# A graph network on one core: the first projection spread over the edge preparation, relation one-hots made a batch ahead, and both lookup one-hots of the second attention loop on ScalarE

## The chip, the core and the metric
The kernel runs on one core of a Trainium2 chip. A core has TensorE (PE, with its weight loads PEld), VectorE (DVE), ScalarE (ACT), GpSimd (POOL), SyncE (SP) and 16 DMA engines. The metric is the device time of the whole kernel in microseconds (us), lower is better.

## The reference
Three graph layers over 6250 nodes of 256 features and 100000 edges, which come sorted by destination. The first two are a graph attention network, the third weighs each edge by relation:

```python
def _gat(x, src, dst, W, a_src, a_dst, b, heads, ch, concat):
    h = (x @ W).reshape(n, heads, ch)
    es = (h * a_src).sum(-1); ed = (h * a_dst).sum(-1)
    e = jax.nn.leaky_relu(es[src] + ed[dst], SLOPE)
    m = jax.ops.segment_max(e, dst, num_segments=n)
    w = jnp.exp(e - m[dst])
    den = jax.ops.segment_sum(w, dst, num_segments=n)
    out = jax.ops.segment_sum(h[src] * (w / den[dst])[:, :, None], dst, num_segments=n)
...
# relation layer
score = h[src] @ w_src + h[dst] @ w_dst + rel_emb[etype] @ w_rel
alpha = jnp.exp(jax.nn.leaky_relu(score))
agg = segment_sum((h[src] + rel_emb[etype]) @ weight_neighbor * alpha, dst)
node_repr = relu(agg) + where(in_deg > 0, h @ loop_weight, h @ evolve_loop_weight)
...
x = _layernorm(x + _L0_gnn_ref(x, edge_index, ...))   # gat with 4 heads, layer norm, relu, gat with 1 head
x = _layernorm(x + _L1_gnn_ref(x, ...))               # relation layer, 200 relations
```

## The kernel before
Nodes are cut into 49 blocks of 128 (`NB`), edges into 782 tiles of 128. A *step* is a pair of an edge tile and a node block that has edges in it; there are 832 of them (`STEPS`), in 52 *batches* of 16 (`U`, `TURNS`). The program is a row of stages; `phase()` puts a barrier and a clearing of the semaphores between two of them:

1. `edge_structure` loads the edges (`load_edges`, L193), skips a sort if they are in order (`order_edges`), and works out for every step its block, sources, destinations and relations (`lay_out_steps`, L401). In the last one VectorE and TensorE alternate: VectorE makes `begun` (L457), TensorE counts it (L521), VectorE makes `steptile` (L485), TensorE multiplies twice (L530, `dst_and_last` and then `packed`), VectorE takes the integer parts apart (L489 to L504), TensorE counts cuts (L537) and transposes 28 pieces (L544), which ScalarE copies (L554) and SyncE stores (L444).
2. `first_projection` (L626): per block of nodes two transposes (L594), a copy by VectorE (L676), two products with W1 and its attention vectors (L605), two copies by ScalarE (L703, L704) and a store (L707).
3. `gat_layer` (L821) with 4 heads, then an epilogue; `gat_layer` with 1 head (`C == 1`), then an epilogue.
4. `relation_layer` (L1630), then its epilogue.

In `gat_layer` GpSimd issues one indirect gather per step (L932) into a ring of 4 batches. In the body of batch `b` the next batch `m` is prepared alongside: ScalarE copies the gathered scores `es_of_batch` (L971) once all 16 gathers of `m` have landed; TensorE transposes them (L1218), VectorE runs scans over them (L1068 to L1096), forms exponents (L1118), and ScalarE the weights (L977). ScalarE weighs the 16 rows of `b` (L1006), TensorE sums each into its block with a one-hot (L1233, `hot` by VectorE, L1033), VectorE adds to `acc` (L1055). A destination's score is looked up by a wide one-hot `dhot` of 128x2048 (VectorE, L1064) and small products (L1189, `vals`). With one head the relation's score is looked up as well, by `ehot`, which ScalarE makes with an Abs and a Relu for each of two halves (L951, L958) out of `elow`, and products (L1201); in the kernel before this is done for batch `b`. Each engine's queue is written out by hand as functions of the position `u` in a batch, and each runs in order. The loads of `dlow`, `cut` and `elow` are on SyncE (L902, L906, L915).

In `relation_layer` the rows have only 16 slots; ScalarE hands out the next indices in halves (L774), makes each relation's one-hot (L1745, L1748) and the exponentials (L1753). At its start ScalarE zeroes one part of `acc` (L1737) and VectorE the other (L1797); VectorE then adds the identity to the loop weights (L1796) and copies two small products (L1828, L1830) before the first scores.

## Time and profile before
| what | us |
|---|---|
| median of 3 runs (lowest, highest) | 3794.55 (3793.53, 3796.44) |
| the profiled execution's own time | 3791.63 |
| its span | 3789.4 |
| busy: PE, DVE, ACT, POOL | 2784.3, 2761.9, 2523.6, 2427.1 |
| the costliest group: gathers at L932, 1664 of them | 1612.4 |
| gathers at L1727, 832 of them | 806.5 |
| sums at L1233, 3328 matmuls | 1385.5 |

Busy time is the time in which an engine has an instruction running. No engine passes 73% of the span, which tells little here, since the stages have different limits: a stage has to be looked at by itself, and in it the wait that ends last. The clock is the TensorE clock that was granted, 1.00 for full speed (2.4 GHz) and 0.50 for half; the mean over the run is 0.811.

### The profile page before, as it was taken

What the parts mean: (1) busy time and instruction counts of PE and PEld (TensorE: products, weight loads), DVE (VectorE), ACT (ScalarE), POOL (GpSimd) and SP (SyncE); (2) the same over time, 40 slices, a digit from 0 to 9 for tenths busy, and PEclk for the clock granted to TensorE, in tenths of its full rate; (3) what the DMA queues carried; (4) which work ended last, traced back from release to release, by engine and by line L of the source; (5) the groups of instructions that cost most, each with busy time, mean ns of one, the idle gap of its engine ahead of it and who ended that gap; (6) DMA issues with size and microseconds to landing.
All of it is one profiled execution on the core that took longest, in us unless ns stands there. A gap on an engine that the chain in (4) does not pass through costs nothing. (4 is left out here: it accounts for less than half of the span.)

```text
span 3789.4 us, 79488 instructions
## 1 busy us (share of the span) xinstructions
PE 2784.3 (73%) x12202; PEld 1716.8 (45%) x12203; DVE 2761.9 (73%) x9300; ACT 2523.6 (67%) x7616; POOL 2427.1 (64%) x2513
## 2 busy tenths in 40 slices
PE   4657677777776457778776777756888888888888
PEld 1534444444444335555454455554344444333357
DVE  3467777777777856767676777686888888888865
ACT  0257877877877547677676676746666666666643
POOL 0177777777777037777777777505777777777730
PEclk8867776777778776776778777757999999999999
DMA  0644444444444135555554555444445445455441
GB/s 20 205 130 130 134 134 131 134 135 130 134 134 126 42 116 154 156 159 149 157 160 148 161 160 149 125 131 140 140 142 145 138 143 145 139 143 144 138 136 68
DMA packets 236154, 512.05 MB, mean 135 GB/s; under 512 B 65687, under 2 KB 128229, under 8 KB 235957
## 3 DMA queue, kind: packets, MB, share of 16 engines
q0 software_dynamic: 119808, 329.87, 31.6%
q1 hardware_dynamic: 109093, 173.78, 14.0%
q10 hardware_dynamic: 7056, 6.53, 0.5%
q14 instruction: 165, 1.35, 0.1%
q8 instruction: 32, 0.52, 0.1%
HBM read 476.02 MB, written 33.95 MB: 135 GB/s over the span
## 5 line engine op out<-in xcount | busy, mean ns | idle before, releaser
L932 POOL DMA_INDIRECT ring<-h_rows,idx x1664 | 1612.4, 969 | 795.4 <-issue 374.5
L1233 PE MATMUL sum<-ring,hot 128*128 128x264 f32 (+1 forms) x3328 | 1385.5, 544 | 35.0 <-ACT ring L1006 8.4
L1006 ACT ACTIVATE ring<-ring 128x64 f32<-128x64 f32 (+1 forms) x4160 | 1182.7, 364 | 0.0
L1727 POOL DMA_INDIRECT rows<-x_rows,idx x832 | 806.5, 969 | 366.2 <-issue 194.1
L1055 DVE TENSOR_TENSOR acc<-acc,sum 128x264 f32 (+1 forms) x1664 | 704.4, 423 | 433.0 <-PE sum L1233 406.3
L1947 PE MATMUL sum<-rows,hot 128*128 128x458 f32 x1664 | 804.6, 597 | 161.3 <-DVE hot L1842 156.7
L1233 PEld LDWEIGHTS sum<-ring,hot 128*128 128x128 f32 x3328 | 746.0, 255 | 214.6 <-issue 57.1
L1033 DVE TENSOR_SCALAR hot<-iota_row,dst_step 128x128 f32<-128x128 f32 x1664 | 504.9, 304 | 124.6 <-PE sum L1233 77.0
L1851 DVE TENSOR_TENSOR acc<-acc,sum 128x458 f32 x832 | 523.7, 629 | 53.3 <-DVE acc L1851 21.8
L1947 PEld LDWEIGHTS sum<-rows,hot 128*128 128x128 f32 x1664 | 289.3, 197 | 407.3 <-DVE hot L1842 187.5
L1745 ACT ACTIVATE distance<-iota_row,et_step 128x200 f32<-128x200 f32 x832 | 374.7, 450 | 26.5 <-issue 11.3
L1748 ACT ACTIVATE rows<-distance 128x200 f32<-128x200 f32 x832 | 308.5, 371 | 26.3
L1842 DVE TENSOR_SCALAR hot<-iota_row,dst_step,alpha 128x128 f32<-128x128 f32 x832 | 284.6, 354 | 9.9 <-issue 0.2
L971 ACT ACTIVATE es_of_batch<-ring 128x64 f32<-128x64 f32 (+1 forms) x104 | 28.1, 270 | 344.4 <-DMA ring<-h_rows,idx 344.3
L1218 PE MATMUL turned_es<-ident,es_of_batch 128*64 128x128 f32 (+1 forms) x104 | 34.5, 332 | 253.1 <-ACT es_of_batch L971 253.0
L951 ACT ACTIVATE rel_distance<-elow,iota_part 128x2048 bf16<-128x2048 bf16 x104 | 206.6, 1986 | 0.0
L1753 ACT ACTIVATE score<-score 128x4 f32<-128x4 f32 x208 | 42.7, 205 | 237.9 <-DVE score L1813 237.6
L958 ACT ACTIVATE ehot<-rel_distance 128x2048 bf16<-128x2048 bf16 x104 | 196.9, 1893 | 0.0
L977 ACT ACTIVATE ring<-exponents 128x64 f32<-128x64 f32 (+1 forms) x104 | 28.6, 275 | 234.3 <-DVE exponents L1118 231.9
L1189 PEld LDWEIGHTS vals<-dst_table,dhot 128*128 128x128 bf16 x1664 | 123.4, 107 | 95.5 <-issue 39.1
L1218 PEld LDWEIGHTS turned_es<-ident,es_of_batch 128*64 128x64 f32 (+1 forms) x104 | 11.1, 106 | 289.8 <-issue 288.8
L1938 PE MATMUL message<-loop_weights,x_turned_block 128*128 128x256 f32 x416 | 130.6, 397 | 6.3 <-issue 6.3
(278 smaller groups left out, 3095.2 us busy)
## 6 DMA issues: line engine op xcount, KB each, us to landing
dlow<-dst_local_by_step SPq DMA_DIRECT2D x156, 512.0 KB
ring<-h_rows,idx POOLq DMA_INDIRECT x1664
elow<-relation_by_step SPq DMA_DIRECT2D x52, 512.0 KB
rows<-x_rows,idx POOLq DMA_INDIRECT x832, 2.8
x_rows<-xin SPq DMA_DIRECT2D x52, 128.5 KB, 2.2
x_block<-x_rows SPq DMA_DIRECT2D x52, 128.0 KB
x_and_loop_rows<-x_and_loop SPq DMA_DIRECT2D x52, 128.0 KB
h_rows<-hout ACTq DMA_DIRECT2D x49, 130.0 KB
```

Of the source, the lines that this page charges most:

```text
L932: pool.indirect_dma_start(out=ring[:, r * U + u, 0:D + C], out_offset=None, in_=rows_d, in_offset=bass.IndirectOffsetOnAxis(ap=idx[:, r * ...
L951: nc.scalar.activation(away[:, :], elow[:, :], ACT.Abs, scale=-1.0, bias=part2[:, x:x + 1]).then_inc(s_away, 1)
L1006: last = nc.scalar.activation(ring[:, slot, o], ring[:, slot, o], ACT.Copy, scale=ring[:, slot, D + c:D + c + 1])
L1033: v.tensor_scalar(hot[:, g, :], k.iota_row[:, 0:P], col(k.dst_step, j * U + g), None, ALU.is_equal).then_inc(s_hot, 1)
L1055: v.tensor_tensor(o, o, ps[u % 4][:, 0:W], ALU.add).then_inc(s_acc, 1)
L1233: nc.tensor.matmul(ps[u % 4][:, 0:W], hot[:, u, :], ring[:, r * U + u, :], start=True, stop=True).then_inc(s_mm, 1)
L1727: pool.indirect_dma_start(out=rows[:, u, 0:D + 1], out_offset=None, in_=k.x1_d, in_offset=bass.IndirectOffsetOnAxis(ap=idx[:, u:u + 1], ax ...
L1745: nc.scalar.activation(away[:, u % 2, :], k.iota_row[:, 0:REL], ACT.Abs, scale=-1.0, bias=col(k.et_step, n)).then_inc(s_away, 1)
L1748: nc.scalar.activation(rows[:, u, ONE_HOT:ONES], away[:, u % 2, :], ACT.Relu, scale=-1.0, bias=1.0).then_inc(s_rel, 1)
L1842: nc.vector.tensor_scalar(hot[:, u, :], k.iota_row[:, 0:P], col(k.dst_step, n), alpha[:, u // QS, u % QS:u % QS + 1], ALU.is_equal, ALU.mu ...
L1851: nc.vector.tensor_tensor(o, o, ps[u % 4][:, 0:W], ALU.add).then_inc(s_acc, 1)
L1947: nc.tensor.matmul(ps[u % 4][:, 0:W], hot[:, u, :], rows[:, u, :], start=True, stop=True).then_inc(s_mm, 1)
```

## The change
The projection's blocks go into the two edge stages (`FirstProjection`): 21 in `load_edges`, the other 28 in `lay_out_steps`, in four groups between TensorE's other work (`FILL`). ScalarE now copies the transposes as well, and SyncE stores. The 28 transposes of step pieces go along in twos with the last 14 blocks. In the second attention layer the relation passes and products are for batch `m` in place of `b`, and `dhot` is made by ScalarE in two passes. In the relation layer's start the order of loads and of VectorE's work is changed, and ScalarE zeroes 37 blocks in place of 25.

```diff
+EARLY = 12
+SPLIT = 3 * NODE_U
+FILL = (24, 32, 34)
...
         edge_structure(k)
-        first_projection(k)
...
+class FirstProjection:
+    def load(self, eng, t, lo, hi):
+        x = self.k.a["x"]
+        if hi * P > N:
+            eng.dma_start(self.xin[0:NLAST, NB - 1, :], x[NFULL * P:N, :]).then_inc(self.s_x[t], 16)
+            hi = NFULL
+        eng.dma_start(self.xin[:, lo:hi, :], x[lo * P:hi * P, :].rearrange("(b p) d -> p b d", p=P)).then_inc(self.s_x[t], 16)
+    def turn(self, pe, n, loaded, more=()):
...
+        after(pe, self.s_xt, i - 1)
+        for z, (x, rows) in enumerate(more):
+            self.k.nc.tensor.transpose(self.tps[n % 2][0:rows, 2 + z, :], x, self.k.ident[:, :])
+        for c in range(2):
+            last = self.k.nc.tensor.transpose(self.tps[n % 2][:, c, :], self.xin[:, n, c * P:(c + 1) * P], self.k.ident[:, :])
+        last.then_inc(self.s_tp, 1)
+    def multiply(self, pe, n):
+        i = n - self.lo
+        pe.wait_ge(self.s_xt, i + 1)
+        after(pe, self.s_out, i - 1)
...
+    def copy(self, act, n, more=(), s_more=None):
...
+        act.wait_ge(self.s_tp, i + 1)
+        for z, (out, rows, scale) in enumerate(more):
+            self.k.nc.scalar.activation(out, self.tps[n % 2][0:rows, 2 + z, :], ACT.Copy, scale=scale).then_inc(s_more, 1)
+        after(act, self.s_mm, i - 1)
+        self.k.nc.scalar.activation(self.xt[n % 2][:, :, :], self.tps[n % 2][:, 0:2, :], ACT.Copy).then_inc(self.s_xt, 1)
+    def read(self, act, n):
+        i = n - self.lo
+        act.wait_ge(self.s_mm, i + 1)
+        after(act, self.s_st[n % NODE_U], 16 * (i // NODE_U))
...
+    def store(self, sp, n):
+        sp.wait_ge(self.s_ev, n - self.lo + 1)
+        sp.dma_start(rows_of(self.k.h1_d, n), self.hout[:, n % NODE_U, :]).then_inc(self.s_st[n % NODE_U], 16)
...
 def load_edges  # sync
+                sp.dma_start(w[:, :, 0:D], k.a["L0_gnn_W1"].rearrange("(c p) n -> p c n", p=P)).then_inc(s_w, 16)
...
                 sp.wait_ge(s_fill, 5)
...
+                for n in range(SPLIT):
+                    first.store(sp, n)
+                first.stored(sp)
+                sp.wait_ge(first.s_x[4], 16)
...
 # tensor
+                first.turn(pe, 0, loaded)
+                for n in range(SPLIT):
+                    first.turn(pe, n + 1, loaded)
+                    if n == 0:
+                        pe.wait_ge(s_wx, 2)
+                    first.multiply(pe, n)
+                    if n == SPLIT - 3:
+                        pe.wait_ge(s_dve, 5)
+                        pe.wait_ge(s_bad, 1)
+                        nc.tensor.matmul(total[0:1, 0:1], bad[:, :], ones[:, :], start=True, stop=True).then_inc(s_tot, 1)
...
 # scalar
+                first.load(act, 0, 0, 1)
+                first.load(act, 1, 1, 7)
+                first.load(act, 2, 7, 14)
+                first.load(act, 3, 14, 21)
+                first.load(act, 4, 21, 28)
+                first.copy(act, 0)
+                for n in range(SPLIT):
+                    first.copy(act, n + 1)
+                    first.read(act, n)
...
 gat_layer  # scalar
+                def dst_away(m):
...
+                    nc.scalar.activation(daway[:, :], dlow[m[1] % 2][:, :], ACT.Abs, scale=-1.0, bias=part2[:, 0:1]).then_inc(s_daway, 1)
+                def dst_hot(m):
...
+                    act.wait_ge(s_daway, j + 1)
+                    after(act, s_vals, j)
+                    nc.scalar.activation(dhot[:, :], daway[:, :], ACT.Relu, scale=-1.0, bias=1.0).then_inc(s_dhot, 1)
...
-                        if C == 1 and exists(b):
+                        if C == 1 and exists(m):
+                            if u == 0:
+                                dst_away(m)
+                            if u == 2:
+                                dst_hot(m)
                             if u == 5:
-                                rel_away(b, 0)
+                                rel_away(m, 0)
...
 # vector
-                    if u == 1:
+                    if u == 1 and C > 1:
                         dve.wait_ge(s_dlow[h], 16 * (j // 2 + 1) if isinstance(j, int) else 16 * (m[0] * 2 + m[1] // 2 + 1))
...
-                if C == 1:
-                    rel_values((TURNS // RB - 1, RB - 1))
...
 relation_steps  # scalar
-                nc.scalar.activation(acc[:, NB // 2:NB, :], zeros, ACT.Copy, scale=0.0).then_inc(s_zero, 1)
+                nc.scalar.activation(acc[:, EARLY:NB, :], zeros, ACT.Copy, scale=0.0).then_inc(s_zero, 1)
...
 # vector
+                nc.vector.memset(rows[:, :, ONES:W], 1.0).then_inc(s_zero, 1)
                 dst_hot(0)
+                dve.wait_ge(s_rt, 1)
+                nc.vector.tensor_copy(relt[:, :, :], turned_ps[:, :, :]).then_inc(s_rc, 1)
+                dst_score(0)
+                rest_of_score(0)
+                nc.vector.memset(acc[:, 0:EARLY, :], 0.0).then_inc(s_zero, 1)
+                dve.wait_ge(s_wr, 1)
...
                 dve.wait_ge(s_wl, 32)
```

TensorE's queue in `lay_out_steps`, from the counts to the first transposes of pieces, in the kernel before (`pair` is a product's place in PSUM, `tps` that of a transposed piece):

```order
L521 MATMUL pair_98<-begun,ones_bf 128x416 x14
L530 MATMUL pair_99<-steptile,dst_and_last 128x416 x14
L530 MATMUL pair_100<-steptile,packed 128x416 x14
L537 MATMUL pair_98<-first_step,ones_col_f 1x416 x2
L537 MATMUL pair_99<-last_step,ones_col_f 1x416 x2
L544 MATMUL tps_101<-ident,dst_step 128x128
```

The same queue after, at the end of the eight blocks that stand ahead of the products (`xt_ps` is the transposed block, `ops` its projection):

```order
L249 MATMUL ops_28<-w1x,xt_24 128x264 x2
L240 MATMUL xt_ps_26<-ident,xin 128x128 x2
L249 MATMUL ops_29<-w1x,xt_25 128x264 x2
L695 MATMUL pair_130<-steptile,dst_and_last 128x416 x14
L695 MATMUL pair_131<-steptile,packed 128x416 x14
L240 MATMUL xt_ps_27<-ident,xin 128x128 x2
L249 MATMUL ops_28<-w1x,xt_24 128x264 x2
L240 MATMUL xt_ps_26<-ident,xin 128x128 x2
L249 MATMUL ops_29<-w1x,xt_25 128x264 x2
L703 MATMUL pair_130<-first_step,ones_col_f 1x416 x2
L703 MATMUL pair_131<-last_step,ones_col_f 1x416 x2
L238 MATMUL xt_ps_27<-ident,dst_step 128x128 x2
```

Two more blocks stand between the products and the counts of cuts, and a piece's transposes now come with a block's. ScalarE's queue in the second attention layer, from one batch's weights to the next batch's scores, in the kernel before:

```order
L977 ACTIVATE ring<-exponents 128x16
L978 ACTIVATE factor<-exponents 1x1
L1006 ACTIVATE ring<-ring 128x256
L941 ACTIVATE idx<-src_step 128x16
L1006 ACTIVATE ring<-ring 128x256
L965 ACTIVATE chain_stop<-chain_cut 1x34
L1006 ACTIVATE ring<-ring 128x256 x2
L971 ACTIVATE es_of_batch<-ring 128x16
```

And after, the same stretch:

```order
L985 ACTIVATE ring<-exponents 128x16
L986 ACTIVATE factor<-exponents 1x1
L1035 ACTIVATE ring<-ring 128x256
L949 ACTIVATE idx<-src_step 128x16
L996 ACTIVATE dst_distance<-dlow_296,iota_part_330 128x2048
L1035 ACTIVATE ring<-ring 128x256
L973 ACTIVATE chain_stop<-chain_cut 1x34
L1035 ACTIVATE ring<-ring 128x256
L1003 ACTIVATE dhot<-dst_distance 128x2048
L1035 ACTIVATE ring<-ring 128x256
L979 ACTIVATE es_of_batch<-ring 128x16
```

Two passes over 128x2048 elements now stand ahead of the copy of the scores; the passes for the relations stand behind it as before.

## Rows read from the trace of the kernel before

**Rows 1.** stages: length, busy us of PE PEld DVE ACT POOL, clock, DMA
```profile
0.00:97.00 97.00, 40.90 (x108) 18.50 (x109) 35.53 (x59) 8.17 (x29) 7.86 (x16) 0.84 0.07 22
97.00:171.00 74.00, 58.82 (x294) 47.48 (x294) 23.31 (x55) 22.86 (x100) 0.00 (x0) 0.90 0.63 182
...
1380.00:2475.00 1095.00, 803.02 (x4628) 535.77 (x4628) 761.29 (x2929) 756.84 (x1301) 805.65 (x832) 0.74 0.51 151
...
2580.00:3660.00 1080.00, 893.12 (x3028) 426.70 (x3028) 880.87 (x2717) 736.58 (x2082) 806.48 (x832) 0.95 0.49 140
```

**Rows 2.** GpSimd's waits in the second layer: total us, times, longest
```profile
POOL ring L932 <- issue: 189.2, 621, 0.3
...
POOL ring L932 <- PE sum L1233: 64.0, 210, 0.3
```

**Rows 3.** timeline to 106 us: start, length, engine, line, what, idle before
```profile
22.09 0.28 DVE L240 TENSOR_SCALAR ident<-iota_row,iota_part 128x128 f32<-128x128 f32 x1 [21.20 <-DMA next_i<-in_dst_dram]
...
28.37 0.17 DVE L451 MEMSET ones_bf<- 112x128 bf16 x1 [3.04 <-PEq L172]
...
51.26 12.66 PE L530 MATMUL pair<-steptile,dst_and_last 112*128 112x416 f32 x28 [14.87 <-DVE steptile L485]
...
63.76 9.94 PE L530 MATMUL pair<-steptile,packed 112*128 112x416 f32 x28
...
77.39 2.93 PE L537 MATMUL pair<-first_step,ones_col_f 128*1 128x416 f32 x4 [3.70 <-DVE first_step L503]
...
105.77 1.11 PE L594 MATMUL tps<-ident,xin 128*128 128x128 f32 x4 [11.96 <-DVE w1x L670]
```

**Rows 4.** timeline of the projection's last blocks and the stage behind
```profile
164.25 1.06 PE L605 MATMUL ops<-w1x,xt 128*128 128x264 f32 x4
...
165.36 1.95 PE L605 MATMUL ops<-w1x,xt 128*128 128x264 f32 x8
...
170.80 0.53 ACT L941 ACTIVATE idx<-src_step 128x16 int32<-128x16 int32 x4 [2.99 <-PEq L172]
```

**Rows 5.** ScalarE by line in 44 batches: busy, mean ns, idle before
```profile
L951 ACT ACTIVATE rel_distance<-elow,iota_part 128x2048 bf16<-128x2048 bf16 x88 | 174.8, 1986 | 0.0
L958 ACT ACTIVATE ehot<-rel_distance 128x2048 bf16<-128x2048 bf16 x88 | 166.6, 1893 | 0.0
L977 ACT ACTIVATE ring<-exponents 128x16 f32<-128x16 f32 x44 | 10.2, 232 | 56.6 <-DVE exponents L1118 54.2 <-issue 2.4
L971 ACT ACTIVATE es_of_batch<-ring 128x16 f32<-128x16 f32 x44 | 10.2, 231 | 201.5 <-DMA ring<-h_rows,idx 201.5
```

**Rows 6.** gathers and compares of layer two (ns min/median/max), one pair
```profile
L932 POOL DMA_INDIRECT ring<-h_rows,idx x832: 942/946/1448, 1381.4 to 2438.8; - x167
...
L932 POOL DMA_INDIRECT ring<-h_rows,idx x832 | 805.6, 968 | 402.6 <-issue 189.2 <-ACT idx L941 149.4 <-PE sum L1233 64.0
...
L1064 DVE TENSOR_SCALAR dhot<-dlow,iota_part x52: 733/747/978, 1397.3 to 2438.7; 128x2048 bf16<-128x2048 bf16 x52
...
1827.81 0.75 DVE L1064 TENSOR_SCALAR dhot<-dlow,iota_part 128x2048 bf16<-128x2048 bf16 x1
...
1827.97 1.41 POOL L932 DMA_INDIRECT ring<-h_rows,idx  x1 [0.30 <-issue]
```

**Rows 7.** timeline of the second layer's tail, ScalarE and VectorE
```profile
2459.58 1.99 ACT L951 ACTIVATE rel_distance<-elow,iota_part 128x2048 bf16<-128x2048 bf16 x1
...
2474.34 0.20 DVE L1155 TENSOR_REDUCE rel_score_by_step<-rel_vals 128x16 f32<-128x48 f32 x1
```

**Rows 8.** timeline of the relation layer's start, ScalarE and GpSimd
```profile
2580.58 9.73 ACT L1737 ACTIVATE acc<-iota_row 128x11450 f32<-128x11450 f32 x1
...
2604.42 0.20 ACT L1753 ACTIVATE score<-score 128x4 f32<-128x4 f32 x1 [9.80 <-DVE score L1813]
...
2600.30 0.94 POOL L1727 DMA_INDIRECT rows<-x_rows,idx  x1 [0.30 <-issue]
2609.02 0.94 POOL L1727 DMA_INDIRECT rows<-x_rows,idx  x1 [7.77 <-ACT idx L774]
```

More of the change, by code:

```diff
@@ L195, in load_edges @@
+def load_edges(k, first, edges, prev_i, next_i, unsorted):
     k.phase()
@@ L398, in _, with lay_out_steps @@
                     pool.wait_ge(s_back, 48)
-def lay_out_steps(k, edges, prev_i, next_i):
+def lay_out_steps(k, first, edges, prev_i, next_i):
     k.phase()
@@ L441, in _ @@
             def _(sp):
-                for m, (n, d) in enumerate((("dst", k.dlo_d), ("et", k.elo_d), ("first", k.cut_d[0]), ("last", k.cut_d[1]))):
-                    sp.wait_ge(s_tc, (m + 1) * NCH)
-                    sp.dma_start(d.rearrange("(c p) e -> p c e", p=P), turned[n][:, :, :]).then_inc(s_out, 16)
+                first.load(sp, 0, 28, 35)
+                first.load(sp, 1, 35, 42)
+                first.load(sp, 2, 42, NB)
+                places = (("dst", k.dlo_d), ("et", k.elo_d), ("first", k.cut_d[0]), ("last", k.cut_d[1]))
+                m = 0
+                for n in range(SPLIT, NB):
+                    first.store(sp, n)
+                    while m < 4 and (m + 1) * NCH <= 2 * (n + 1 - rest_from):
+                        x, d = places[m]
+                        sp.wait_ge(s_tc, (m + 1) * NCH)
+                        sp.dma_start(d.rearrange("(c p) e -> p c e", p=P), turned[x][:, :, :]).then_inc(s_out, 16)
+                        m += 1
+                first.stored(sp)
                 sp.wait_ge(s_out, 64)
@@ L516, in _, with project @@
             def _(pe):
+                def project(lo, hi):
+                    for n in range(lo, hi):
+                        first.turn(pe, n + 1, loaded, to_turn(n + 1))
+                        first.multiply(pe, n)
+                first.turn(pe, SPLIT, loaded)
+                project(SPLIT, FILL[0])
                 pe.wait_ge(s_one, 2)
@@ L539, in _ @@
                 last.then_inc(s_any, 1)
-                for m, x in enumerate((k.dst_step, k.et_step, first_step, k.last_step)):
-                    for c in range(NCH):
-                        n, at = min(P, STEPS - c * P), m * NCH + c
-                        after(pe, s_tc, at - 1)
-                        nc.tensor.transpose(tps[at % 2][0:n, :], x[:, c * P:c * P + n],
-                                            k.ident[:, :]).then_inc(s_tp, 1)
+                project(FILL[2], NB)
             @block.scalar
@@ L548, in _ @@
             def _(act):
-                act.wait_ge(s_fill, 4)
-                for m, (n, scale) in enumerate((("dst", 1.0), ("et", 1.0), ("first", -BIG), ("last", -BIG))):
-                    for c in range(NCH):
-                        rows, at = min(P, STEPS - c * P), m * NCH + c
-                        act.wait_ge(s_tp, at + 1)
-                        nc.scalar.activation(turned[n][0:rows, c, :], tps[at % 2][0:rows, :], ACT.Copy,
-                                             scale=scale).then_inc(s_tc, 1)
@@ L559, in ahead @@
-def ahead(i, u, lead):
-    if u + lead < NODE_U:
-        return i, u + lead
-    return None if isinstance(i, int) and i == NODE_TURNS - 1 else (i + 1, u + lead - NODE_U)
-def node_turns(eng, leads, work):
-    for lead, stage in leads:
-        for u in range(lead):
-            stage(0, u)
-    def body(i):
-        for u in range(NODE_U):
-            for lead, stage in leads:
-                place = ahead(i, u, lead)
-                if place is not None:
-                    stage(*place)
-            work(i, u)
-    turns(eng, NODE_TURNS, body)
@@ L583, in pe_project @@
[L583 to L609 removed]
+                first.copy(act, SPLIT)
@@ L612, in rows_of @@
+                for n in range(SPLIT, NB):
+                    if n == SPLIT + 3:
+                        act.wait_ge(s_fill, 4)
+                    first.copy(act, n + 1, turned_to(n + 1), s_tc)
+                    first.read(act, n)
 def rows_of(dram, n):
     return dram[bass.ds(n * P, P), :] if not isinstance(n, int) else dram[n * P:(n + 1) * P, :]
-def store_turn(k, eng, dram, tile, i, s):
-    n = i * NODE_U
-    src = tile[:, n:n + NODE_U, :] if isinstance(n, int) else tile[:, bass.ds(n, NODE_U), :]
-    dst = dram[n * P:(n + NODE_U) * P, :] if isinstance(n, int) else dram[bass.ds(n * P, NODE_U * P), :]
-    with k.nc.allow_non_contiguous_dma(reason="a few numbers of each node"):
-        eng.dma_start(dst.rearrange("(b p) d -> p b d", p=P), src).then_inc(s, 16)
```

248 lines of the change are left out of this document (108 added, 140 removed).

## The prediction, made before the changed kernel was run

> **What bounds the kernel now.** I read the stages first [rows 1]. Two of the four rows that matter are long: the second attention layer (1380 to 2475 us) and the relation layer (2580 to 3660). In both GpSimd issues exactly 832 indirect gathers. Next come GpSimd's own waits in the second layer [rows 2]: they all read "issue" or "PE sum" at no more than 0.3 us each, so it starts a gather about every 0.95 + 0.30 = 1.25 us and nobody holds it back. 832 x 1.25 = 1040 us of that stage's 1095. Whatever another engine gains inside these loops is worth nothing unless it shortens a gather, the ramp into the loop or the tail behind it. The two early rows [rows 1] are the opposite: 171 us in which TensorE works 41 of 97 us and then 59 of 74, and GpSimd almost nothing. There the stages stand one behind another, and putting them side by side is worth its whole length.
>
> **First projection, taken apart.** Before, edge loading ends and step layout starts at 28.37; the counts of first_step start at 77.39; the projection's stage begins near 97 [rows 1], its first transpose is at 105.77, and the first attention layer's indices are made at 170.80 [rows 3, 4]. After, 21 of the 49 blocks are projected while the edges load, 28 inside the layout.
> - Loading stage. The weights took from the stage's start near 97 [rows 1] to 105.77 [rows 3], some 8 us. They now share the DMA engines with 28 blocks of x, and all five x loads are issued from ScalarE before its first copy, so I take 10 us. The steady price of a block is 1.11 us (164.25 to 165.36) [rows 4]; the first three run on the slow clock and I estimate 5.6 us for them, at twice 1.11 rounded down. So 5.6 + 18 x 1.11 = 25.6, and TensorE ends at 35.6. The last read, the stores' landing and the change of stage: 170.80 less the last product's end at 165.36 + 1.95, 3.5 us [rows 4], and here a second stage change (the sort, skipped) comes too, say 42 in all. The layout therefore starts at 42 in place of 28.37: 13.6 us later. SyncE has the edge transfers ahead of the 21 stores, and the rows buffer is seven blocks deep, so a late store can hold ScalarE; that, and the edges, which landed at 22 us even alone [rows 3], put the bounds at 38 and 50.
> - Layout up to the counts. 77.39 - 28.37 = 49.0 us, a chain on VectorE with TensorE's two big products in it. Three blocks now stand ahead of the 14 count passes (4 to 6 us, and 14 x 0.355 = 5 for the passes) and eight between these and the products (9 us at full clock, 18 at half). The products are wanted 51.26 - 28.37 = 22.9 us in, so at full clock the cover holds with 3 to 5 us left, and at half clock it does not. Because TensorE then arrives busy, the first product should cost the 9.94 us of the second and not 12.66 [rows 3]: -2.7. So 46.3 us, and the counts, eight passes at half clock before, take 2.8 and not 4.5 (9.94/28 = 0.355 each): 49.1 us in.
> - Behind it come 15 blocks and the 28 transposes, two per block. TensorE pays 1.11 + 2 x 0.11; with ScalarE's two extra copies I take 1.45, so 21.8 us, and 3.5 to the next stage: 74.4 us after the layout's start.
> The first layer starts at 42 + 74.4 = 116.4 in place of 170.8: **-54.4 us**; with the bounds above and 1.25 to 1.9 us for each of the last blocks, -40 to -61.
>
> **Both lookup one-hots on ScalarE, second layer.** Two passes are added per batch, an Abs and a Relu of 128x2048, 1986 + 1893 ns [rows 5], 3.9 us; one VectorE compare of 747 ns goes [rows 6]. ScalarE's waits in 44 batches were 201.5 us for the gathered scores and 56.6 for the exponents [rows 5]: 5.9 us per batch of some 20.4. Its own work is thus 14.5 us and becomes 18.4, with the exponent wait (1.3) 19.7, under the 20.2 of 16 gathers. The new passes stand directly ahead of the score copy, whose time is set by the gather's landing, so they eat the 4.6 us wait and nothing behind it moves. Queued behind them are three products of the batch, for which TensorE has no use before the score transposition anyway. Cost: nothing, with 0.5 us of cover left in each batch; without it each us costs 52.
> The gain is on GpSimd. A gather's median is 946 ns but its mean is 968 [rows 6]: 832 x 0.022 = 18.3 us of stretched ones. The row at 1827.97 lasted 1.41 us, and the 747 ns compare ran from 1827.81 beside it [rows 6]. Going through about 20 such compares the stretch beside them is 0 to 0.5 us, some 0.2 in the mean; 52 x 0.2 = **-10.5 us**. Bounds: all 18.3, or nothing if other VectorE work takes the same place.
> On this the Trainium skill, SBUF — State Buffer, section "Who interferes with whom", states that VectorE in a two-port mode locks GpSimd out for the whole instruction and that ScalarE never does. The row agrees on who is stretched, but a full lock of 0.747 us in each of 52 batches would give 39 us, and the rows hold only 18.3 in all: the sum goes by the rows.
>
> **Relation one-hots a batch earlier.** The work is moved and not removed: in the body of batch b the passes for b + 1 are made. In the loop nothing changes. In the prologue four passes (7.8 us) now lie between batch 0's scores and its weights, which delay these by a few us at most, and GpSimd has 64 slots (80 us of gathers) before it needs one back: 0. In the tail the last batch loses its four passes and their 32 products; the first pass starts at 2459.58 and the layer's last reduction is at 2474.34 [rows 7], 14.8 us later. VectorE's one-hots and additions of that batch stay in those 14.8 us, and I estimate them at 11 to 12, so of the 7.8 only about **-3 us** shows (0 to -7).
>
> **Relation layer's start.** GpSimd fills its 16 slots by 2600.30, and its next gather is at 2609.02 [rows 8]: 8.72 against 1.25, a hole of 7.5 us. What ends last is ScalarE's first exponential at 2604.42, which waited for VectorE. After, the VectorE chain is shorter (it zeroes 12 blocks and not 24, and the loop weights come last) and ScalarE's zeroing longer: 9.73 us for 25 blocks [rows 8], 14.4 for 37, from 2580.58 to 2595.0. Then four pairs of relation passes (3.1) and the table load (1.28): exponential at 2599.4 in place of 2604.4. So **-5 us**; ScalarE is now what ends last. Bounds -3 and -6.
>
> **Sum.** 54.4 + 10.5 + 3 + 5 = 72.9 us off the profiled execution's 3791.63 (span 3789.4 and 2.2 around it) is 3718.7. The median of the runs shown, 3794.55, is 2.9 above that execution, so 3721.6; I say **3722**.
>
> **Rivals.**
> - *The loading stage is held by stores and shared DMA.* If layout starts near 50 and a last block costs 1.7: the first term is 43 in place of 54, total 3733. For it: the edges landed at 22 us even alone [rows 3], and TensorE's 19th block waits for the check on them. Against: at 1.11 us a block TensorE gets there at about 32 us, ten later. 15%.
> - *Nothing on GpSimd.* The stretches move to the next VectorE instruction: 3732. For it: gathers were also stretched beside other VectorE work (18.3 against 10.5). 13%.
> - *ScalarE becomes the bound of layer two.* The exponent wait is 1.3 in the mean; if every batch had twice that, 14.5 + 3.9 + 2.7 = 21.1 per batch, 52 x 0.9 = 47 over the present 20.2 and 10.5 not gained: 3722 + 47 + 0 = about 3770. 7%.
> - *Slower than before.* The same place, its full price: if the score copy's wait is not slack but a latency in a loop with the gathers (a later copy, a later sum, a later free slot), the added 3.9 us stand in each batch, 52 x 3.9 = 203, and the total is 3721.6 + 10.5 + 203 = 3935. It decides against the change once a batch passes 20.4 + 62/52 = 21.6 us. Against it: GpSimd never waits more than 0.3 [rows 2] with four batches of slots. 3%.
> - *The change does not do what it says:* the projection's blocks don't fit the gaps at half clock and push VectorE's chain, 8 blocks 1.1 us longer: +9, about 3731. 4%.
>
> **Chances.** 58% for my forecast; the first, second and fifth rival are beside it inside the range, which runs from 3706 (all bounds half taken) to 3744. The measurement tells 0.2%, 7.6 us, from no change: all but the slower rival and a little beside it are faster: 0.96, same 0.01, slower 0.03.
>
> **What would show it.** The indices of layer one at 116 (110 to 127). Product pairs in the layout both near 9.9 us. In layer two ScalarE's wait for gathers down from 4.6 to about 1 us per batch, GpSimd's gather mean at 0.955 or so, and no wait of it over 0.3. The hole at the relation layer's start 2.5 to 3 us and not 7.5. I am wrong if ScalarE never waits for gathers in layer two, or if layer one starts after 130.

## The result, and the profile after

The changed kernel takes 3735.51 us (median of four runs, 3729.36 to 3738.84) against 3795.49 us before: a ratio of 0.9844, 95% interval 0.9831 to 0.9857. Timed again later in five rounds it was 3734.27 us against 3792.55, ratio 0.9845 (0.9832 to 0.9859). It is faster by 60 us, and in the second comparison by 58; 73 were forecast. The time lies inside the range of 3706 to 3744, 13.5 us above the forecast of 3722.

The profiled execution took 3738.84 us, the slowest of its four, so terms are compared stage by stage and not by the whole span. The head of the page of after (busy us, share of the span, instructions):

```profile
span 3737.0 us, 79025 instructions
## 1 busy us (share of the span) xinstructions
PE 2799.6 (75%) x12202; PEld 1720.3 (46%) x12203; DVE 2710.0 (73%) x9198; ACT 2734.0 (73%) x7769; POOL 2415.8 (65%) x2514
```

Each engine has free time over the whole span. What decides is where one stage ends and the next begins. These rows of after's timelines (start, length, engine, line, what, idle before it) answer to [rows 3, 4, 8]:

```profile
35.72 1.09 DVE L352 TENSOR_TENSOR down<-edges_int 112x895 f32<-112x895 int32 x1 [22.03 <-DMA next_i<-in_dst_dram]
...
57.99 0.17 DVE L608 MEMSET ones_bf<- 112x128 bf16 x1 [7.71 <-PEq L175]
...
80.88 12.27 PE L695 MATMUL pair<-steptile,dst_and_last 112*128 112x416 f32 x28 [5.88 <-DVE steptile L642]
...
106.63 1.56 PE L703 MATMUL pair<-first_step,ones_col_f 128*1 128x416 f32 x4 [1.47 <-DVE first_step L660]
...
133.88 0.53 ACT L949 ACTIVATE idx<-src_step 128x16 int32<-128x16 int32 x4 [3.98 <-PEq L175]
...
2557.07 0.95 POOL L1754 DMA_INDIRECT rows<-x_rows,idx  x1 [2.52 <-PE sum L1974]
```

The layout starts at 57.99 us, where I had said 42 and, before, it was 28.37. The first layer's indices come at 133.88 in place of 170.80. Its neighbour in the queue started at 2553.54, so the hole at the relation layer's start is 3.53 us from gather to gather, and was 8.72 [rows 8].

The second layer's gathers, first as times of one (ns min/median/max, first and last start), then as a group of the lines:

```profile
L940 POOL DMA_INDIRECT ring<-h_rows,idx x832: 942/947/1215, 1348.2 to 2393.4; - x167
...
L940 POOL DMA_INDIRECT ring<-h_rows,idx x832 | 792.9, 953 | 404.9 <-issue 185.0 <-ACT idx L949 151.7 <-PE sum L1260 68.3
```

The median stayed at 947 ns, the mean went from 968 to 953 [rows 6] and the longest from 1448 to 1215. First to last, 1057.4 us became 1045.2. GpSimd's waits in that loop, and ScalarE's over 44 batches of it (total us, times, longest):

```profile
POOL ring L940 <- issue: 185.0, 607, 0.3
POOL ring L940 <- ACT idx L949: 151.7, 1, 151.7
POOL ring L940 <- PE sum L1260: 68.3, 224, 0.3
```

```profile
ACT ring L985 <- DVE exponents L1147: 56.3, 40, 2.5
ACT es_of_batch L979 <- DMA ring<-h_rows,idx: 27.2, 29, 2.1
```

GpSimd still never waits more than 0.3 us inside the loop. ScalarE's wait for gathers fell from 201.5 us [rows 5] to 27.2, while the gathers started no later.

What each term gave, from two profiles of each kernel (the second ones are among the experiments):

| step | forecast | first pair of profiles | second pair |
|---|---|---|---|
| first projection: indices of layer 1 | -54.4 | 170.80 to 133.88: -36.9 | 170.30 to 133.06: -37.2 |
| layer 1, first gather to layer 2's first | 0 | 1209.4 to 1213.2: +3.8 | 1211.8 to 1211.1: -0.7 |
| layer 2, first to last gather | -10.5 | 1057.4 to 1045.2: -12.2 | 1057.8 to 1044.9: -12.9 |
| its tail, last gather to next stage | -3 | 36.88 to 36.29: -0.6 | 36.90 to 34.32: -2.6 |
| hole at the relation layer's start | -5 | 8.72 to 3.53: -5.2 | 8.63 to 3.54: -5.1 |

The terms add up to 51.1 us in the first pair, whose spans differ by 52.4 (3789.4 and 3737.0), and to 58.5 in the second, whose spans differ by 60.1 (3792.0 and 3731.9).

One row stands out, the first: it lies outside the prediction's own bounds of -40 to -61. The second row is scatter of the profiles: its code did not change, and its sign did.

### The profile page after: what moved, and what is told of

It reads as the page before. It is cut to its first block and busy times, and to the rows that moved or that the text cites. A ratio compares the mean times of both kernels' runs of the same rounds, so it can differ in the third digit from the quotient of the medians.

```text
span 3737.0 us, 79025 instructions
## 1 busy us (share of the span) xinstructions
PE 2799.6 (75%) x12202; PEld 1720.3 (46%) x12203; DVE 2710.0 (73%) x9198; ACT 2734.0 (73%) x7769; POOL 2415.8 (65%) x2514
## 5 line engine op out<-in xcount | busy, mean ns | idle before, releaser
L1260 PE MATMUL sum<-ring,hot 128*128 128x264 f32 (+1 forms) x3328 | 1410.1, 552 | 38.2 <-ACT ring L1035 10.6
L1260 PEld LDWEIGHTS sum<-ring,hot 128*128 128x128 f32 x3328 | 753.7, 258 | 214.7 <-issue 60.0
L979 ACT ACTIVATE es_of_batch<-ring 128x64 f32<-128x64 f32 (+1 forms) x104 | 27.9, 269 | 151.6 <-DMA ring<-h_rows,idx 151.4
```

The lines of the kernel that those rows point to most:

```text
L1260: nc.tensor.matmul(ps[u % 4][:, 0:W], hot[:, u, :], ring[:, r * U + u, :], start=True, stop=True).then_inc(s_mm, 1)
```

## Experiments on the loading stage

The stage was to end at 42 us and ended at 57.99. Two rows of ScalarE in it, from the waits up to 56 us, give the place (total us, times, longest):

```profile
ACT hout L269 <- PE ops L249: 12.0, 19, 2.1
ACT hout L269 <- DMA h_rows<-hout: 11.9, 1, 11.9
```

and the timelines of SyncE's queue and of ScalarE say why, with the time of the 21 stores of the stage from issue to landing:

```profile
9.72 8.93 SPq L324 DMA_DIRECT2D edges_int<-in_edge_type_dram  x1
...
19.00 6.49 SPq L329 DMA_DIRECT2D next_i<-in_dst_dram  x1
...
27.02 26.01 SPq L276 DMA_DIRECT2D h_rows<-hout  x21
...
0.76 11.09 ACTq L226 DMA_DIRECT2D xin<-in_x_dram  x5
...
35.91 0.39 ACT L269 ACTIVATE hout<-ops 128x260 f32<-128x260 f32 x1 [11.91 <-DMA h_rows<-hout]
...
DMA to landing us min/median/max: 1.7/2.1/8.0
```

ScalarE read seven blocks by 24 us and then needed the first row buffer back. Its store could be issued only at 27.02, because SyncE stood 8.93 and 6.49 us at two edge transfers, and it landed at 35.9. So 3.0 us of the 11.9 passed before the issue and 8.9 behind it. The longest store took 8.0 us to land where the median took 2.1, and ScalarE went on 0.2 us after VectorE had the edges (35.72). Theory 1 is this place behind the edges, with seven buffers. Theory 2 is that x crowds the edges on the DMA engines (they land at 35.72 and not 22.09 [rows 3]). Theory 3 prices the issue of a DMA on ScalarE. Four kernels were each timed and profiled once, on one chip with the kernel before (3788.24 us): 3730.24, 3733.24, 3727.46 and 3725.41 us in the order below.

**Stores issued by ScalarE.**

```
-                for n in range(SPLIT):
-                    first.store(sp, n)
-                first.stored(sp)
...
                     first.read(act, n)
+                    first.store(act, n)
+                first.stored(act)
```

> The changed kernel with one edit: in the loading stage ScalarE issues the store of each block's rows itself, right behind its read, in place of SyncE, whose queue holds the edge transfers ahead of them. Theory 1 (the stores stand behind the edges in SyncE's queue, the seven row buffers fill, and ScalarE is held 11.91 us at block 8): that wait goes, TensorE reaches the check near block 19 at about 37 us, where the edges land at 35.7, and step layout starts near 47 us and not at 57.99; the layer-1 indices come near 123 in place of 133.88. Theory 2 (the x blocks crowd the edges on the DMA engines, and TensorE's check waits for the edges whatever the stores do): the wait goes too, but the edges still land at 35.7 or later, TensorE waits there for them, and the layout starts at 48 or later. Theory 3 (issuing a store costs ScalarE more than it saves, as its five x loads took 11.09 us to issue): each block costs 1 us more, and the layout starts at 58 or later.

Measured: layout start 57.18, indices 132.49. ScalarE's timeline:

```profile
17.45 7.26 ACTq L276 DMA_DIRECT2D h_rows<-hout  x1
24.81 0.38 ACT L262 ACTIVATE xt<-xt_ps 128x256 f32<-128x256 f32 x1 [7.32 <-issue]
...
44.57 0.33 ACTq L276 DMA_DIRECT2D h_rows<-hout  x1
45.00 0.38 ACT L262 ACTIVATE xt<-xt_ps 128x256 f32<-128x256 f32 x1 [0.38 <-issue]
```

The wait for a row buffer is gone and almost nothing is won (57.18 against 57.99 and, in the second profile, 57.19). The first store stands 7.26 us behind ScalarE's own five loads, and each later one adds 0.33 us and a 0.38 us gap, so that a block costs about 1.25 us (copies at 43.75 and 45.00) and not 1.11. Theory 3 comes nearest for this edit, but not in its size per block (0.14 us more and not 1); the store was moved from one blocked queue into another.

**The last three x loads spread out.**

```
-                first.load(act, 2, 7, 14)
-                first.load(act, 3, 14, 21)
-                first.load(act, 4, 21, 28)
...
                     first.read(act, n)
+                    if n in (1, 7, 13):
+                        t = 2 + n // 6
+                        first.load(act, t, 7 * (t - 1), 7 * t)
```

> The changed kernel with one edit: ScalarE issues only the first two x loads (blocks 0 to 6) at its start and the other three behind the reads of blocks 1, 7 and 13. Theory 1 (the order in SyncE's queue holds the stage): the first store still lands only behind the edges, ScalarE still waits some 10 us at block 8, and the layout starts at 54 to 58 us as against 57.99. Theory 2 (the x traffic delays the edges from 22.1 to 35.7 us): the edges land near 25 to 28, the stores follow at once, the wait of 11.91 us shrinks to 2 or less, and the layout starts near 46 to 48 us.

Measured: layout start 53.98, indices 129.30. Half of theory 2 is true: the edges land at 28.88, and the buffer wait is gone. But a load issued at 16.47 let block 7's copy begin only at 28.99:

```profile
28.88 1.09 DVE L352 TENSOR_TENSOR down<-edges_int 112x895 f32<-112x895 int32 x1 [16.48 <-DMA next_i<-in_dst_dram]
```

```profile
16.47 0.38 ACTq L226 DMA_DIRECT2D xin<-in_x_dram  x1
...
28.99 0.38 ACT L262 ACTIVATE xt<-xt_ps 128x256 f32<-128x256 f32 x1 [7.62 <-PE xt_ps L240]
```

ScalarE's wait of 11.91 us turned into one of 7.62 for x: theory 2 counted on a load that lands in time.

**Both edits together.**

> Both edits: ScalarE issues the stores, and the last three x loads come behind blocks 1, 7 and 13. Both theories expect no wait for a row buffer. Theory 1 expects no more than the stores alone give, a layout start near 46 to 47 us. Theory 2 expects that only here the edges are in (25 to 28 us) before TensorE comes to the check, and the layout starts near 42 us, as forecast, with the indices of layer 1 near 118. Theory 3 (a store's issue is dear on ScalarE) expects 50 or more.

Measured: layout start 55.82, indices 132.32, 1.4 and 0.2 us earlier than with the first edit alone. The edges were in at 29.33 and TensorE never waited for them at its check, which came at 47.73. But the late x load was there again (ScalarE waited 7.06 us at block 7, and the check was delayed by that). The 42 us that theory 2 expected of both edits did not come; as the edit brought this wait of its own, it does not show what early edges alone would give.

**21 row buffers.**

```
-        self.hout = k.sb(ctx, "hout", [P, NODE_U, D + HEADS])
+        self.hout = k.sb(ctx, "hout", [P, SPLIT, D + HEADS])
...
-        after(act, self.s_st[n % NODE_U], 16 * (i // NODE_U))
+        if self.lo:
+            after(act, self.s_st[n % NODE_U], 16 * (i // NODE_U))
```

> The changed kernel with 21 row buffers in the loading stage in place of 7; the stores stay in SyncE's queue behind the edges. Theory 1 (the seven buffers hold ScalarE): its wait of 11.91 us goes, TensorE reaches the check near 37 us, and all 21 stores are issued from about 27 us on; layout start 45 to 49. Theory 2 (the transfers themselves are late: edges landing at 35.7 and stores behind them): TensorE waits at the check and the stage then waits for its last stores, so 50 or later.

Measured: layout start 46.67, indices 122.93. VectorE's and SyncE's rows of this kernel:

```profile
35.50 1.09 DVE L357 TENSOR_TENSOR down<-edges_int 112x895 f32<-112x895 int32 x1 [21.33 <-DMA next_i<-in_dst_dram]
...
38.89 0.14 DVE L361 TENSOR_SCALAR unsorted<-bad_total 1x1 int32<-1x1 f32 x1 [0.98 <-PE bad_total L375]
46.67 0.17 DVE L613 MEMSET ones_bf<- 112x128 bf16 x1 [7.63 <-PEq L175]
```

```profile
26.88 14.90 SPq L277 DMA_DIRECT2D h_rows<-hout  x21
```

The edges land as late as in the changed kernel and the stores are issued as late, and still 11.3 of the 16 missing us come back. The blocks run at 1.11 us one behind another until the check, at which TensorE hardly waits. Theory 1 holds in what counts: the seven buffers made ScalarE wait for stores that came behind the edges. How much of a store's lateness is its place in SyncE's queue and how much the shared DMA engines, no run separates; by the rows above the landing was the larger part. The late edges cost nothing by themselves here.

**Is it kept to the end, and what are the other 4.7 us?** Two kernels, timed in five rounds beside the changed one. The first is the last again, the second also moves the load of blocks 21 to 27, which this stage does not read:

```
-                first.load(act, 4, 21, 28)
...
                     first.read(act, n)
+                    if n == 7:
+                        first.load(act, 4, 21, 28)
```

> The changed kernel with 21 row buffers in the loading stage, timed in rounds. Its first profile had the layout start at 46.67 us (57.99 before this edit) and the layer-1 indices at 122.93 (133.88). If these 11 us are kept to the end, the ratio to the kernel before is about (3735.5 - 11)/3795.5 = 0.981; if later stages take them back (by TensorE's clock, or gathers that start at another time), 0.984 as for the changed kernel.

> As the last, and ScalarE's fifth x load (blocks 21 to 27, which the loading stage doesn't read) moves behind the read of block 7: in the trace ScalarE issued four loads by 4.8 us and stood 8.43 us at the fifth. If that stand is what delays the first product (15.05 us): it starts near 12, the edges land earlier than 35.5, and the layout starts near 44 and not 46.67. If the weights' landing sets the first product instead: 14 us and the layout at 46. If TensorE's check waits for the edges anyway: no gain.

Measured: 21 buffers alone 3721.75 us (3720.70 to 3727.64), ratio 0.9808 (0.9795 to 0.9822); with the late load 3724.55 us, 0.9816 (0.9802 to 0.9829); the changed kernel itself in the same rounds 3734.27, 0.9845. So 12.5 us are kept to the end, against some 10 to 11 at the indices (122.97 for 133.06): nothing is taken back. The late load gave 0.3 us at the layout's start (46.45 against 46.74) and none in time; the 2.8 us between the two kernels are too few to call one the better. ScalarE was free at 4.7 us and the first product still came at 13.81 and not 12:

```profile
9.93 0.69 PE L240 MATMUL xt_ps<-ident,xin 128*128 128x128 f32 x2 [4.85 <-DMA xin<-in_x_dram]
13.81 2.13 PE L249 MATMUL ops<-w1x,xt 128*128 128x264 f32 x4 [3.19 <-DVE w1x L352]
```

It waited for the attention columns that VectorE makes out of the weights: 10.90 to 13.76, four operations of 0.69 us. These four were in my 10 us, since before they ran from 102.86 to 105.72, ahead of the transpose at 105.77 [rows 3]. What grew is the landing. The weights' first load was issued at 97.47 before and VectorE could start at 102.86, 5.4 us later; here it was issued at 0.75 and VectorE started at 10.90, 10.1 us later:

```profile
97.47 0.38 SPq L648 DMA_DIRECT2D w1x<-in_L_gnn_W_dram  x1
...
102.86 0.69 DVE L668 TENSOR_TENSOR w_times_a<-w1x,a_rows 128x512 f32<-128x512 f32 x1 [18.46 <-DMA a_rows<-in_L_gnn_a_dst_dram]
```

```profile
10.90 0.69 DVE L351 TENSOR_TENSOR w_times_a<-w1x,a_rows 128x512 f32<-128x512 f32 x1 [6.56 <-DMA a_rows<-in_L_gnn_a_dst_dram]
```

With only two x loads ahead (the second and third kernel of this part) it started at 9.54 and 9.11, so 1.4 to 1.8 us of this go with the x loads; the rest is open. The microsecond that the late load won at the first product (14.64 without it) it lost at the check, where TensorE waited 1.2 us for the edges, landed at 35.30.

On how long the edges take, the trace of before shows one thing more. While they load alone, the DMA engines' mean share is 0.19 to 0.20 and the rate 74 to 79 GB/s (windows of before: length, busy us of five engines, clock, DMA share, GB/s):

```profile
6.00:10.00 4.00, 0.00 (x0) 0.00 (x0) 0.00 (x0) 0.00 (x0) 0.00 (x0) 1.00 0.19 74
10.00:14.00 4.00, 0.00 (x0) 0.00 (x0) 0.00 (x0) 0.00 (x0) 0.00 (x0) 1.00 0.19 79
```

0.19 is three engines out of 16. The Trainium skill, DMA: Bandwidth & Descriptors, section "Why a DMA increments its semaphore by 16 and not by 1", states that a copy runs on the largest number of engines up to 16 that divides the size of the slowest dimension on both of its sides. Here this is the rows: the three large transfers have 111, 3 x 37, so three engines, which agrees. A load cut into 96 and 15 rows was not tried; what it would give stays open.

## Experiments on the second layer and its tail

**The second lookup one-hot back on VectorE.**

```
-                            if u == 0:
-                                dst_away(m)
-                            if u == 2:
-                                dst_hot(m)
...
-                    if u == 1 and C > 1:
+                    if u == 1:
```

> The changed kernel with one edit: in layer 2 the second lookup one-hot is again the one compare on VectorE (a mean of 747 ns before), and ScalarE's two passes for it go. The theory that these compares stretch the gathers beside them: the gathers' mean rises from 0.953 back to about 0.968 us and layer 2's 832 gathers take 1057 us and not 1045.2, +12 us; nothing else moves. Rival (the 12 us came from something else in the layer, as the code that is one batch earlier): the mean stays near 0.953 and the 832 gathers near 1045.

**One more compare on VectorE, on tiles of its own.**

```
+                    if u == 1 and C == 1:
+                        v.tensor_scalar(again[:, :], still[:, :], k.iota_part[:, 0:1], None, ALU.is_equal).then_inc(s_again, 1)
```

> The changed kernel with one more VectorE compare of 128x2048 bf16 to bf16 in each batch of layer 2, on a tile of its own that nobody reads, at the place where the second lookup one-hot's compare stood. If any such compare stretches the gathers beside it, and not the data it touches: the gathers' mean is again 0.965 to 0.97 us and the layer's 832 gathers take 10 to 12 us more than 1045.2. If a full lock of GpSimd for the whole compare held: 52 x 0.75 = 39 us more. If the old compare cost only what waited for it (its readers), not what ran beside it: 0 to 1 us.

The four kernels of this part ran beside one of before at 3799.33 us; these two took 3753.95 and 3744.56 us, the next two 3736.88 and 3736.65. The gathers of layer 2 with the one-hot back, then with the extra compare:

```profile
L940 POOL DMA_INDIRECT ring<-h_rows,idx x832: 945/949/1475, 1352.3 to 2410.6; - x167
```

```profile
L942 POOL DMA_INDIRECT ring<-h_rows,idx x832: 942/946/1454, 1350.1 to 2404.6; - x167
...
L1101 DVE TENSOR_SCALAR again<-still,iota_part x52: 734/747/980, 1367.3 to 2404.0; 128x2048 bf16<-128x2048 bf16 x52
```

1058.3 and 1054.5 us against the changed kernel's 1045.2: +13.1 and +9.3. In the first profile all gathers are 3 ns longer, the shortest too (945 against 942), which explains 832 x 0.003 = 2.5 of the 13.1; 10.6 stay. The second is a compare that nobody waits for and that touches nothing of the layer, and it gives back three quarters of the gain. So three quarters come from what runs beside a gather, and not from what the compare makes; the last quarter, 2.9 of 12.2 us, this run leaves open. It is 9.3 / 52 = 0.18 us for a compare of 0.747 us.

The Trainium skill, SBUF — State Buffer, section "Who interferes with whom", speaks of an exclusive lock for the whole instruction, held by whichever of the two engines issues first. If each of the 52 compares held GpSimd up for all of its 0.747 us, that would be 39 us; the runs show 9.3 to 13.1. Who disturbs whom agrees with the page, the size of such a full lock does not, and the measurement decides. How many compares came first, no row here counts.

**One more ScalarE pass in each batch.**

```
+                            if u == 13:
+                                nc.scalar.activation(again[:, :], still[:, :], ACT.Abs, scale=-1.0, bias=part2[:, 0:1]).then_inc(s_again, 1)
```

> The changed kernel with one more ScalarE Abs pass of 128x2048 in each batch of layer 2, on tiles of its own, behind the relation passes. ScalarE has some 0.6 us of waits for gathers and about 1 us for exponents left in a batch of 20.1. If these are all its slack: 1.97 us more makes it the bound, each batch becomes 0.4 to 1.3 us longer, and the layer 20 to 68 us longer, with GpSimd now waiting for free slots. If the waits seen are only a part of it (the engine catches up elsewhere): under 5 us more. The first says that the change used up ScalarE's room in this loop.

Measured: first to last gather 1045.4 us against 1045.2, no change. ScalarE's waits over 900 us of the loop, to be held against the 56.3 and 27.2 of the changed kernel above, and the added pass:

```profile
ACT es_of_batch L981 <- DMA ring<-h_rows,idx: 5.7, 12, 1.3
ACT ring L987 <- DVE exponents L1155: 2.0, 6, 0.4
```

```profile
L1026 ACT ACTIVATE again<-still,iota_part 128x2048 bf16<-128x2048 bf16 x45 | 89.4, 1986 | 0.0
```

83.5 us of waits became 7.7, both kinds alike. A pass stands 1.99 us in its row, but the next instruction starts 1.89 us behind its start (2403.32 and 2405.21 in the tail of after), so the 44 or 45 passes cost some 84 us in sequence, and they went into the waits. I had put the slack at 1.6 us a batch, and the first theory expected 20 to 68 us more; it is 1.9, all waits of the stretch divided by its 44 batches, and the pass just fits. After it 7.7 / 44 = 0.2 us are left: only now is the engine full.

**The relation one-hots in their own batch again.**

```
-                    if C == 1:
-                        load_types(j)
+                    if C == 1 and exists(batch(q, r, -1)):
+                        load_types(j - 1)
...
-                                rel_away(m, 0)
+                                rel_away(b, 0)
```

> The changed kernel with the relation one-hots of layer 2 made in their own batch again; the second lookup one-hot stays on ScalarE. By my forecast the four passes and their products return to the layer's tail: from the last gather to the next stage 36.3 + 3 = 39 us. By the trace of the changed kernel (VectorE's additions at 0.63 us a step end last there, and TensorE's clock is half): 36.3 to 37 us, and the move was worth nothing. A third outcome: inside the loop ScalarE's passes now stand between the scores and the same batch's products, and with only 0.6 us of slack the loop gets slower by more than 5 us.

**Before and after, each profiled again.**

> The kernel before, unchanged, for a second profile. In nine profiles of changed kernels the stretch from layer 2's last gather to the next stage was 31.8 to 36.3 us and went with TensorE's granted clock there (0.65 to 0.89); the one profile of before had 36.88 us at 0.64. If the relation one-hots' earlier place is worth 3 to 4 us at the higher clock, this profile shows 35 us or more at any clock; if it is worth nothing, 32 to 33 us at a clock of 0.85 or more. The same profile shows how much the stretch between the first layer's last gather and the second's first (150.4 us before, 151.1 to 156.8 in the others) scatters by itself.

> The changed kernel, unchanged, timed beside the two before it on the same chip and profiled a second time. Same early part: layout start at 57.99 and indices at 133.9 within 0.5 us. If the tail of layer 2 goes with the granted clock, it is 36.3 us only at a clock near 0.65 and 32 to 33 at 0.85 or more. Ratio to the kernel before 0.984.

With the one-hots in their own batch again the loop takes 1046.0 us first to last gather, the same, so the third outcome is out, and the tail 36.44 us, as before the change. To read that, five windows of 31.5 us, each from 5 us behind the last gather (length, busy us of PE PEld DVE ACT POOL, clock, DMA share, GB/s). In order: before; before again; after; the kernel with ScalarE's stores; the one with the one-hots in their own batch.

```profile
2443.78:2475.28 31.50, 28.17 (x150) 19.53 (x149) 21.89 (x81) 25.99 (x38) 0.00 (x0) 0.64 0.05 17
```

```profile
2446.10:2477.60 31.50, 22.38 (x149) 14.67 (x147) 22.54 (x85) 25.75 (x38) 0.00 (x0) 0.89 0.05 17
```

```profile
2398.39:2429.89 31.50, 27.25 (x117) 17.79 (x116) 21.95 (x82) 18.20 (x33) 0.30 (x1) 0.65 0.00 1
```

```profile
2395.50:2427.00 31.50, 20.90 (x117) 12.28 (x115) 25.19 (x102) 19.49 (x36) 0.31 (x1) 0.88 0.11 33
```

```profile
2395.50:2427.00 31.50, 23.60 (x149) 14.98 (x147) 21.63 (x82) 25.29 (x37) 0.15 (x1) 0.85 0.06 18
```

Before, the tail is 36.88 us at 0.64 and 36.90 at 0.89: the clock does not matter there, and the engine with the most to do apart from TensorE is ScalarE, with 26 us. After, with 18 to 19.5 us on ScalarE, it is 36.29 us at 0.65, 34.32 at 0.77 and 31.78 at 0.88. The eleven profiles with the earlier one-hots have 31.8 to 36.3 us, 33.6 in the mean, 3.3 less than before. The one with the late one-hots has 36.44 at 0.85. Rows of after's tail:

```profile
2411.41 6.88 ACT L1035 ACTIVATE ring<-ring 128x256 f32<-128x256 f32 x17
...
2416.65 10.20 PE L1260 MATMUL sum<-ring,hot 128*128 128x258 f32 x32
```

and of the kernel with ScalarE's stores, whose last gather is at 2390.5 and not 2393.4:

```profile
2408.83 2.36 PE L1259 MATMUL sum<-ring,hot 128*128 128x258 f32 x8
2411.78 7.66 PE L1259 MATMUL sum<-ring,hot 128*128 128x258 f32 x24 [0.58 <-DVE acc L1083]
```

The last 32 products take 10.2 us in the one and 10.6 in the other, two to each addition on VectorE; what differs is when they begin: 23.3 us after the last gather at 0.65, 18.3 us at 0.88. That the clock is the reason is read from eleven profiles in which the tail shortens as the clock rises; no edit set the clock. So the earlier one-hots are worth 0.6 us where TensorE is slow and 5 where it is fast. Why the clock differs in such a tail is open: the same kernel had 0.65 and 0.77.

The second profile of after repeats the early part: layout start 57.19, indices 133.06, with ScalarE's wait for a row buffer in the same place, 10.36 us. The second of before has 151.4 us between the layers' gathers, where the first had 150.4; the other kernels have 151.1 to 156.8. After's two are 152.6 and 151.2. Of the 3.8 us that layer 1 seemed to lose nothing is left to explain by the change.

## Why the prediction was right in its range and wrong in its largest term

- **Loading stage: missed, and it is the largest miss.** "The layout therefore starts at 42", bounds 38 and 50. It started at 57.99, outside them, and by the prediction's own last sentence (wrong if layer one starts after 130) this step was wrong: 133.88. The working named the cause, a late store behind the edges with seven buffers, and priced it, together with late edges, at 8 us at most; it was 11.3 (10.5 in the second profiles), shown by the kernel with 21 buffers. I should have put the times side by side: the edges land at 22 us even alone, with 28 blocks of x beside them at 35.7, the first store is issued behind them and landed with them, and ScalarE needs the buffer at 24. The other 4.7 us are the first product, at 15.05 us with 21 buffers and not at 10: the weights took 10.1 to 10.6 us from issue to VectorE's start where they had taken 5.4 (I allowed some 2 us for sharing the DMA engines), and ScalarE stood at its own fifth load and then loaded its function table until 14.5. The 5.6 us for the first three blocks were wrongly worked out (three times twice 1.11 is 6.7) and came near by luck: 5.1 in the changed kernel, 13.74 to 18.85.
- **Layout up to the counts' start: 48.6 us measured, 46.3 forecast; to their end 51.5, forecast 49.1.** The products were wanted 22.89 us in, as said (22.9). The step that failed is "TensorE then arrives busy". Its blocks ran out at 75.0, it idled 5.88 us, its granted clock was 0.51 over the next 4.6 us (80.88 to 85.50), and the first product took 12.1 us to the start of the second and not 9.94. That is 2.2 of the 2.3 us. The working contradicted itself here: a cover that "holds with 3 to 5 us left" is a TensorE that idles for 3 to 5 us ahead of the product. The counts were at full clock, 1.4 us each, as said.
- **Last blocks: 1.33 us each for 1.45**, and with the change of stage 24.4 us for 25.3. Together with the product the stretch from layout to indices was 75.9 us (both profiles) against 74.4. With the 16.0 of the stage this is the whole difference, 54.4 - 36.9 = 17.5.
- **Lookup one-hot on ScalarE: right in mechanism, 12.2 and 12.9 us for 10.5.** The rival against it, that other VectorE work takes the same place, did not happen. (52 x 0.2 is 10.4 and not 10.5.) The cover on ScalarE was there as worked out: 0.5 us and an exponent wait of 1.3 a batch were forecast, 1.9 in all was measured, and the added Abs pass showed that the exponent wait is cover too.
- **Tail: -3 forecast, -3.3 in the mean of eleven profiles, -0.6 in the first pair**, a scatter of 0.6 to 5.1 that I did not see coming. The prediction looked at ScalarE and VectorE in the tail and not at TensorE's clock.
- **Relation layer's start: right.** The first exponential came 18.9 us after the indices (2533.63 to 2552.48), forecast 19.0; the hole's wait was 2.52 us.
- **Rivals.** The first one, "held by stores and shared DMA", is what happened, given 15% with 3733 us. Its half about stores is shown; its half about TensorE's check is not, since the late edges cost nothing until the store was out of the way. Its total is near for partly wrong sizes: it had the layout start near 50 (57.99 measured) and a last block at 1.7 us (1.33). The price of the third, about 3770, leaves out the 10.5 us that its own text does not gain; with them it is about 3779. The slower one, a batch loop through ScalarE's wait, is refuted beyond this change: 3.9 and even 5.9 us more per batch moved no gather.

The time fell inside the range because the other terms came out as forecast or a little better and the range reached over the first rival. The largest term lay outside its own bounds, so that part is luck; the likeliest case needed the layout to start at 42 us and did not have it.

## What to carry to other kernels

When work is moved beside a load phase, write down for each buffer when it is wanted back, when the queue that frees it can first issue, and when that transfer can land: a store behind slow loads held its producer until those loads had landed (3.0 us to the issue, 8.9 to the landing), and moving the store to another queue that is also full of loads did not help; enough buffers for the phase did (12.5 us here for one tile made larger). Price the loads at the head of a chain by what else is in flight beside them (10.1 us here, 5.4 before). In a tail read the clock of the engine that will be last once the present one is relieved.

## What the runs showed of the hardware that I had not expected

- Issuing a load cost the engine little at first and whole microseconds later. ScalarE issued four x loads by 4.5 to 4.8 us and stood 7.3 us at the fifth (8.43 with 21 buffers); SyncE stood 8.93 us at a transfer of 2.1 KB; a store of 130 KB stood 7.26 us behind loads and mostly 0.33 us otherwise.
- A load of 896 KB issued at 16.47 us, with stores and edges beside it, was usable only at 28.3, when TensorE's first transpose of it started.
- A VectorE compare on tiles that nobody reads lengthens the gathers beside it by 0.18 us, a quarter of its own 0.747.
- Two profiles of one kernel had TensorE's granted clock at 0.65 and 0.77 over the same 31.5 us of its tail, which lasted 36.3 and 34.3 us.
